# Making an edge network's second layer inside the destination sort instead of in the front end

### Which function is being tuned?

```python
h = jnp.maximum(_layernorm(x, axis=-1), 0.0)
# first layer, with row, col = src, dst
W_k = ssp(edge_attr @ wk1_w + wk1_b) @ wk2_w + wk2_b      # ssp(x) = softplus(x) - log 2
keys_j = W_k[:, None, :] * h_keys[col] @ wkl_w + wkl_b
qk = jnp.sum(queries_i * keys_j, -1) / jnp.sqrt(jnp.float32(DK))
...                                                       # softmax of qk over the edges of one row
W_v = ssp(edge_attr @ wv1_w + wv1_b) @ wv2_w + wv2_b
msg_j = W_v[:, None, :] * h_values[col] @ wvl_w + wvl_b
aggr = jax.ops.segment_sum(alpha[:, :, None] * msg_j, row, num_segments=N).reshape(N, HID)
x = x + ...                                               # dense part and layer norm
# second layer: graph attention over the same edges, batch norm, a dense network
```

### What was edited?

The front end now ends with two passes of VectorE over `E.X` in place, one for each part that Ln finishes; the 26 chunks with `W2` are gone, and `W2` and its bias live on into the sort. In the sort, ScalarE copies the group of `E.X` to `ssp` one group ahead; TensorE adds, into the columns 128 to 383 of the PSUM bank `wide`, the bias (one product with a row of ones) and two products of 128 columns with `W2`; ScalarE's payload copy reads that PSUM instead of `E.X`. The turned node block moves from the bank that this now uses into the bank of the tables' products. With it the turn moves from the second group of step it - 1 to the first group of step it, after the wait `s_rest`; ScalarE's copies of the turned block follow the payload of that group, and copy `E.h0T` first.

```diff
--- before.py
+++ after.py
@@ -390,7 +390,8 @@
         self.M = sb(n + "_hM", [B, 512], F32)
         both = ps(n + "_hps", [P, 2 * B], F32)
         self.ps, self.ramp = both[0:B, 0:B], both[:, B:2 * B]
-        self.psb = ps(n + "_hpsb", [B, 512], F32)
+        wide = ps(n + "_hpsb", [P, 512], F32)
+        self.psb, self.psX = wide[0:B], wide[:, P:3 * P]
         self.oh_ready = sem(n + "_hoh_ready")
         self.counted = sem(n + "_hcounted")
         self.done = sem(n + "_hdone")
@@ -599,8 +600,8 @@
         self.t2 = sb("t_t2", [B, 2 * 68], BF16)
         self.WKV = sb("t_WKV", [B, 2 * B], F32)
         self.WQ = sb("t_WQ", [B, 68], F32)
-        self.ps = ps("t_ps", [P, 2 * B + 2 * 68], F32)
-        self.psT = psT
+        both = ps("t_ps", [P, 2 * B + 2 * 68 + P], F32)
+        self.ps, self.psT = both[:, 0:2 * B + 2 * 68], both[:, 2 * B + 2 * 68:]
         names = ("x", "zero", "var", "sq", "sd", "w", "wc", "M", "q", "h", "hs", "T", "hT", "tab", "t1", "rest", "t2", "third", "taken")
         (self.s_x, self.s_zero, self.s_var, self.s_sq, self.s_sd, self.s_w, self.s_wc, self.s_M, self.s_q, self.s_h, self.s_hs,
          self.s_T, self.s_hT, self.s_tab, self.s_t1, self.s_rest, self.s_t2, self.s_third, self.s_taken) = (sem("t_" + k) for k in names)
@@ -662,6 +663,7 @@
 def tables_tensor_turn(nc, pe, E, T, it):
 
     pe.wait_ge(T.s_hs, it + 1)
+    pe.wait_ge(T.s_rest, it + 1)
     pe.sem_inc(T.s_taken, 1)
     nc.tensor.transpose(T.psT[0:B, 0:P], T.hs[:, :], E.ident[:, :]).then_inc(T.s_T, 1)
 
@@ -670,9 +672,9 @@
 
     act.wait_ge(T.s_T, it + 1)
     turned = T.psT[0:B, 0:P].rearrange("p (j c) -> p j c", j=2)
+    nc.scalar.activation(E.h0T[:, bass.ds(it * P, P)], T.psT[0:B, 0:P], ACT.Copy)
     nc.scalar.activation(T.hT1[:, :], T.psT[0:B, 0:P], ACT.Copy)
     nc.scalar.activation(T.hT2[:, :, :, :], bc(turned[:, :, None, :], [B, 2, 2, B]), ACT.Copy).then_inc(T.s_hT, 1)
-    nc.scalar.activation(E.h0T[:, bass.ds(it * P, P)], T.psT[0:B, 0:P], ACT.Copy)
 
 
 def tables_tensor_products(nc, pe, T, it):
@@ -2196,24 +2198,22 @@
...
-        psW = [pst(f"e_psW{k}", [P, CW]) for k in (0, 1)]
+        psW = pst("e_psW", [P, P])
-        W2 = tmp("W2", [P, P])
+        W2, b2 = E.W2, E.b2
-        b2 = tmp("b2", [P, P])
-        ssp = E.x1_all[:, 0:2 * CW].rearrange("p (k c) -> p k c", k=2)
-        s_at, s_T, s_Tc, s_N, s_Nc, s_exp, s_ln, s_ssp, s_W, s_Wc, s_b, s_taken = (
-            sem("e_" + k) for k in ("at", "T", "Tc", "N", "Nc", "exp", "ln", "ssp", "W", "Wc", "b", "taken"))
+        s_at, s_T, s_Tc, s_N, s_Nc, s_exp, s_ln, s_b, s_taken = (
+            sem("e_" + k) for k in ("at", "T", "Tc", "N", "Nc", "exp", "ln", "b", "taken"))

@@ -2327,20 +2327,10 @@
                 histogram_close(nc, H)
                 wide_base_tensor(nc, pe, E, H)
                 pe.wait_ge(s_w, 16 * 4 * G)
-                nc.tensor.matmul(psW[0][:, 0:P], E.ones[:, :], W2[:, :], start=True, stop=True).then_inc(s_b, 1)
+                nc.tensor.matmul(psW[:, :], E.ones[:, :], W2[:, :], start=True, stop=True).then_inc(s_b, 1)
                 pe.wait_ge(s_Tc, n + 2)
                 pe.wait_ge(s_Nc, n + 2)
                 pairs_tensor(nc, pe, E, H, Q)
-                with pe.Fori(0, n // 2) as it:
-                    for par in (0, 1):
-                        c1 = two(it, par)
-                        pe.wait_ge(s_ssp, c1)
-                        pe.wait_ge(s_Wc, c1)
-                        pe.sem_inc(s_taken, 1)
-                        for q in range(NG):
-                            ins = nc.tensor.matmul(psW[par][:, q * P:(q + 1) * P], ssp[:, par, q * P:(q + 1) * P],
-                                                   W2[:, :], start=True, stop=True)
-                        ins.then_inc(s_W, 1)
 
             @block.scalar
             def _(act):
@@ -2421,9 +2411,8 @@
                 wide_base_vector(nc, dve, E, H, link, E.T0D[:, :], E.blkD[:, :])
                 pairs_vector_masks(nc, dve, E, H, Q, link)
                 dve.wait_ge(s_b, 1)
-                link(nc.vector.scalar_tensor_tensor(b2[:, :], psW[0][:, 0:P], -float(np.log(2.0)), b2[:, :],
+                link(nc.vector.scalar_tensor_tensor(b2[:, :], psW[:, :], -float(np.log(2.0)), b2[:, :],
                                                     ALU.mult, ALU.add))
-                dve.sem_inc(s_Wc, 2)
                 dve.wait_ge(s_src, 64)
                 split_keys(nc, link, E.key0[:, 0, 0:NT0], idx[:, 0], E.hiS0[:, :], E.loS0[:, :], ti)
                 link(nc.vector.tensor_copy(E.identb[:, :], E.ident[:, :]))
@@ -2437,23 +2426,10 @@
                 link(nc.vector.tensor_copy(E.iotab[:, :], E.iota[:, 0:B]))
                 link(nc.vector.tensor_scalar(E.notafter[:, :], E.after[:, :], -1.0, None, ALU.add))
                 pairs_vector_list(nc, dve, E, Q, link)
-                done = 0
-                for k, pairs in enumerate((n // 4, n // 2)):
+                for k, c in enumerate(cuts):
                     dve.wait_ge(s_ln, k + 1)
-                    with dve.Fori(done, pairs) as it:
-                        for par in (0, 1):
-                            c = at_chunk(it, par)
-                            dve.wait_ge(s_Wc, two(it, par))
-                            nc.vector.scalar_tensor_tensor(ssp[:, par], E.X[:, c], 0.0, U_[:, c], ALU.max,
-                                                           ALU.add).then_inc(s_ssp, 1)
-                        for par in (0, 1):
-                            dve.wait_ge(s_W, two(it, par))
-                            nc.vector.tensor_tensor(
-                                E.X[:, at_chunk(it, par)].rearrange("p (q c) -> p q c", q=NG),
-                                psW[par][:, :].rearrange("p (q c) -> p q c", q=NG),
-                                bc(b2[:, None, :], [P, NG, P]), ALU.add).then_inc(s_Wc, 1)
-                    done = pairs
-                dve.wait_ge(s_Wc, n + 2)
+                    last = nc.vector.scalar_tensor_tensor(E.X[:, c], E.X[:, c], 0.0, U_[:, c], ALU.max, ALU.add)
+                link(last)
 
 
 def phase_sort_dst(nc, E, a, sem):
@@ -2471,7 +2447,7 @@
         Q = (NT0 + 2 * GS) // 4
         keys = tmp("keysD", [P, 2, NT0 + 2 * GS], BF16)
         HS = Hist(nc, tmp, pst, sem, "S", NT0)
-        T = Tables(nc, E, tmp, pst, sem, HS.psb)
+        T = Tables(nc, E, tmp, pst, sem)
         s_norm = sem("t_norm")
         with ExitStack() as st2:
             flat = st2.enter_context(nc.sbuf_tensor("flatD", [Q, 4, P], BF16))
@@ -2510,7 +2486,8 @@
         R = Rank(nc, tmp, pst, sem, "RD", HS.ramp)
         s_hz = sem("s_hzS")
         pay = tmp("payD", [P, 2, GS, E.RD], F32)
-        s_link, s_pay, s_taken = sem("s_linkD"), sem("s_payD"), sem("s_takenD")
+        ssp = tmp("sspD", [P, GS * W], F32)
+        s_link, s_pay, s_taken, s_ssp, s_X = (sem(k + "D") for k in ("s_link", "s_pay", "s_taken", "s_ssp", "s_X"))
         with nc.Block() as block:
             @block.sync
             def _(sp):
@@ -2527,39 +2504,54 @@
                 pe.wait_ge(s_hz, 1)
                 histogram_open(nc, pe, HS)
 
-                def both(it, counted, made, turned):
+                def payload(it, par):
+                    pe.wait_ge(s_ssp, nth(it, par))
+                    if par or not isinstance(it, int) or it:
+                        pe.wait_ge(s_pay, nth(it, par, 0))
+                    nc.tensor.matmul(HS.psX, E.ones[0:1, :], bc(E.b2[0:1, None, :], [1, 2, P]), start=True, stop=False)
+                    for q in (0, 1):
+                        last = nc.tensor.matmul(HS.psX[:, q * P:(q + 1) * P], ssp[:, q * P:(q + 1) * P], E.W2[:, :],
+                                                start=False, stop=(q == 1))
+                    last.then_inc(s_X, 1)
+
+                def both(it, counted, made):
                     def first():
+                        payload(it, 0)
                         if counted:
                             histogram_group(nc, pe, HS, it * 2 - 1, 1)
+                        if made:
+                            tables_tensor_turn(nc, pe, E, T, it)
 
                     def second():
+                        payload(it, 1)
                         histogram_group(nc, pe, HS, it * 2, 0)
-                        if turned:
-                            tables_tensor_turn(nc, pe, E, T, it + 1)
 
                     rank_tensor_group(nc, pe, E, R, it, 0, first)
                     if made:
                         tables_tensor_products(nc, pe, T, it)
                     rank_tensor_group(nc, pe, E, R, it, 1, second)
 
-                tables_tensor_turn(nc, pe, E, T, 0)
-                both(0, False, True, True)
-                with pe.Fori(1, T.n - 1) as it:
-                    both(it, True, True, True)
-                both(T.n - 1, True, True, False)
+                both(0, False, True)
+                with pe.Fori(1, T.n) as it:
+                    both(it, True, True)
                 for it in range(T.n, n):
```

(25 more changed lines are left out.)

### What did one profiled run look like?

The page is one execution under the profiler, slowest core; times in us unless marked ns, Lnnn a source line. Parts: engine busy times, 40 slices in busy tenths (PEclk is TensorE's granted clock), DMA queues, the critical chain, the costliest instruction groups (busy, mean ns, idle before and its releaser), DMA issues. The chain is left out here.

```text
span 3065.8 us, 47305 instructions
## 1 busy us (share of the span) xinstructions
PE 1982.9 (65%) x12997; PEld 1368.1 (45%) x12998; DVE 1672.6 (55%) x3692; ACT 551.5 (18%) x1243; POOL 1311.3 (43%) x1330
## 2 busy tenths in 40 slices
PE   7747666665367777774774674433644756988997
PEld 3434333432244444443663663323534645764333
DVE  5667666665366666664886654444355566642001
ACT  4603323322011111111330001000000000022221
POOL 2107777777177777772000000777777730000000
PEclk9975555555576666665555875555555555589998
DMA  9961111111333333332550841653333431210000
GB/s 142 266 173 44 37 39 39 38 41 28 144 102 98 101 101 101 100 99 87 160 160 7 273 144 13 171 136 80 100 84 95 103 60 41 61 33 0 0 0 10
DMA packets 142999, 269.19 MB, mean 88 GB/s; under 512 B 50539, under 2 KB 57459, under 8 KB 142692
## 3 DMA queue, kind: packets, MB, share of 16 engines
q1 hardware_dynamic: 83428, 158.27, 18.5%
q0 software_dynamic: 50944, 90.02, 12.8%
q10 hardware_dynamic: 8576, 20.29, 1.7%
HBM read 176.44 MB, written 93.60 MB: 88 GB/s over the span
## 5 line engine op out<-in xcount | busy, mean ns | idle before, releaser
L1626 POOL DMA_INDIRECT y_g<-table,srcI x440 | 434.9, 989 | 237.1 <-issue 133.6
L920 POOL DMA_INDIRECT by_src<-payS,RS_row x440 | 434.2, 987 | 205.0 <-issue 139.0
L2627 POOL DMA_INDIRECT by_dst<-payD,RD_row x416 | 403.1, 969 | 192.1 <-issue 129.4
L1729 PE MATMUL y_ps<-rows,y_val 128*128 x1248 | 285.7, 420 | 60.9 <-DVE y_val L1862 58.5
L1729 PEld LDWEIGHTS y_ps<-rows,y_val 128*128 128x128 f32 x1248 | 272.0, 330 | 96.0 <-issue 96.0
L846 PE MATMUL psKV<-scratch,ohDT 128*128 x1320 | 180.7, 282 | 77.5 <-DVE payS L894 77.5
L1862 DVE SCALAR_TENSOR_TENSOR y_val<-y_nodes,keyD,y_lg 128x128 f32 x624 | 170.9, 346 | 107.4 <-issue 107.4
L846 PEld LDWEIGHTS psKV<-scratch,ohDT 128*128 128x128 bf16 x1320 | 136.0, 104 | 139.2 <-issue 104.3
L2065 PE MATMUL d_ps<-d_hn,d_w1T 128*128 128x448 f32 x448 | 184.1, 557 | 17.8 <-ACT d_hn L2110 17.8
L1381 POOL MEMSET scratch<- 1x3200 f32 x1 | 2.8, 2757 | 400.9 <-POOLq L1228 400.9
L208 PE MATMUL RS_psP<-RS_ohlo,RS_ohhi 128*128 128x512 f16 x448 | 98.0, 389 | 79.6 <-DVE RS_ohlo L195 79.6
(11 more groups left out here) (566 smaller groups left out, 4104.3 us busy)
## 6 DMA issues: line engine op xcount, KB each, us to landing
by_src<-unset POOLq DMA_DIRECT2D x8, 3770.0 KB
l_rows<-by_src SPq DMA_DIRECT2D x58, 520.0 KB, 3.5
a_rows<-by_src SPq DMA_DIRECT2D x58, 520.0 KB, 4.4
rows<-by_dst_h SPq DMA_DIRECT2D x78, 292.0 KB
by_dst_h<-y_g ACTq DMA_DIRECT2D x55, 292.0 KB, 2.3
RS_line<-line_src SPq DMA_DIRECT2D x57, 256.0 KB, 3.3
lineD<-line_dst SPq DMA_DIRECT2D x57, 256.0 KB, 3.5
y_line<-line_dst SPq DMA_DIRECT2D x57, 256.0 KB, 3.5
```

Source lines behind the costliest of these rows:

```text
L920: nc.gpsimd.indirect_dma_start(out=E.ss_rows, out_offset=bass.IndirectOffsetOnAxis(ap=R.row[:, par, j:j + 1], axis=0), in_=pay[:, par, j, ...
L1626: nc.gpsimd.indirect_dma_start(out=g[:, par, j, :], out_offset=None, in_=E.table1, in_offset=bass.IndirectOffsetOnAxis(ap=E.srcI[:, i * GS ...
L1729: nc.tensor.matmul(psA[u][:, bass.ds(at[WIN + j], 1), 0:V], val[:, u, j], rows[:, u, bass.ds(at[j], 1), 0:V], start=False, stop=False)
L2627: nc.gpsimd.indirect_dma_start(out=E.sd_rows, out_offset=bass.IndirectOffsetOnAxis(ap=R.row[:, par, j:j + 1], axis=0), in_=pay[:, par, j, ...
```

### How fast was the old version?

| | before |
|---|---|
| median of three runs | 3071.98 us (3069.98 to 3073.11) |
| profiled execution, its own time | 3067.57 us |
| span of its profile | 3065.8 us |
| mean granted TensorE clock | 0.639 |
| TensorE matmul busy | 1982.9 us (65%) |
| VectorE busy | 1672.6 us (55%) |
| ScalarE busy | 551.5 us (18%) |
| GpSimd busy | 1311.3 us (43%) |

### What was expected?

The prediction took the VectorE and TensorE ping-pong to bound the front end's close and GpSimd's scatters to pace the sort loop. Terms: -33 + 8 + 7 = -18 us, giving 3,054 us, range 3,034 to 3,092.

### Did it help?

New time over old: 1.0056, so slower.

| | before | after |
|---|---|---|
| median of six runs each | 3072.35 us (3067.49 to 3074.01) | 3085.36 us (3084.14 to 3088.46) |
| ratio to before | 1 | 1.0056, interval 1.0045 to 1.0066 |
| profiled execution, its own time | 3067.57 us | 3086.09 us |
| span of its profile | 3065.8 us | 3084.3 us |
| mean granted TensorE clock | 0.639 | 0.665 |

What follows compares the result with a forecast made beforehand.

Steps and rivals of the forecast that it cites:

- 33 us from the front end: Front end's second layer: bias additions, waits and 26 pieces give way to two passes of 14.3 us; ends 33 us earlier.
- 8 us given back there: End of the front end: table filling on full DMA engines runs on under the node feature loads, costing 8 us.
- 7 us lost in the sort: Sort loop: the TensorE and ScalarE chain makes a pair take 20.4 to 21 us, some 7 us over 25 pairs.
- the added products fit into TensorE's idle time: Sort: about 2 us of added products per group at half clock fit, as TensorE is busy 67 of 100 us.
- the way that the forecast hoped: Sort: the chain of 21 to 23 us per pair at clock 0.53 shortens if denser work raises the clock.
- the bad case of 23 us per pair: Sort: clock stays at half, chain takes 23 us per pair, 65 us lost, time 3,112 us; slower was given 0.25.

### Why was the prediction wrong?

The forecast was 18 us faster: 33 us from the front end, 8 us given back there, 7 us lost in the sort. The kernel became 0.56% slower. Up to the last scatter of the sort the same three terms measured 2.8 us gained, 0.5 us given back and 14.8 us lost, which is 12.5 us slower.

**The step that failed is the first: that the front end ends when VectorE is done.** VectorE did get done 33.3 us earlier (192.8 to 159.5 us), by the two passes of 6.6 and 7.6 us that the forecast had put at 14.3 us. But the next stage starts when all engines have closed the front end's block, and GpSimd, which fills the table `by_src` there, closes it only when its drain behind that fill is over. The drain ended at 197.7 us in the kernel before and at 194.9 us in the kernel after; the next stage started 0.3 us behind it each time, so it moved by 2.8 us and not by 33. Those 2.8 us are the queue's own: the last piece of the fill was issued 1.7 us earlier and drained in 1.1 us less. The chunks that the change took away did not end the stage at all: VectorE had ended 4.7 us ahead of the drain already. The row with which GpSimd's drain began at 172.7 us and took 24,987 ns was in the trace of the kernel before. That this is the cause was shown by moving three eighths of the fill out of the front end into the sort: then the drain ended at 151.2 us, VectorE was the last at 157.0, and the next stage started at 157.2 instead of 195.2 us. The same move in the kernel before brought the next stage forward by only 5.7 us, since there VectorE's chunks hold the front end to 192 us. With the fill moved in both kernels the change is worth 15.5 us (3066.12 against 3081.61) when ScalarE issues it, and 15.1 us (3054.32 against 3069.41) when SyncE issues it in small pieces. So it is the fill that turned a gain of about 15 us into a loss.

**The full DMA engines were seen and read the wrong way.** The DMA share of 1.01 in the last 48 us of the front end was taken as a burden for the loads of the next stage, which were to run beside the fill (8 us). As the kernel stands nothing follows until the drain is over, so there was little to collide with: from the next stage's start to the first scatter it took 36.4 us before and 36.9 us after. Only with a part of the fill issued by ScalarE at the head of the sort was there such a collision, and it cost more than 8 us: the same way took 57.6 us in the changed kernel.

**The loss in the sort was of the forecast kind, and twice its size.** Forecast: the added products fit into TensorE's idle time, but the node block, now turned behind the payload of its own pair of groups, holds TensorE at the tables' products; 20.4 to 21 us per pair, 7 us in all. Measured: 549.1 against 534.3 us from first to last scatter, so 21.1 us per pair (549.1 by 26) and 14.8 us in all, with TensorE standing 3.5 us per pair for ScalarE's copy. With the tables' products put into the second group, and all else as changed, the loop took 532.9 us and the whole kernel 0.9994 of the kernel before. So the added products, some 2 us per group, cost the loop nothing in that place, as forecast, and the place of the tables' products costs the 15 us. Both numbers that the forecast set against each other were a little off: the scatters pace a pair at 20.55 us (534.3 by 26), where it had read 20.4, and the circle through TensorE and ScalarE takes 21.1, where its 7 us go with about 20.7. The loss is the small difference of the two, which is why it doubled.

With both losses taken away at once, three eighths of the fill issued by ScalarE in the sort and the tables' products in the second group, the changed kernel took 3049.76 us, where the kernel before with the same fill took 3081.61: 31.9 us, nearly all that VectorE's earlier end had promised.

**The clock went the way that the forecast hoped.** The granted clock from 300 to 700 us rose from 0.51 (TensorE busy 266 of 400 us) to 0.63 (310 us), a mix of its two levels, 1.2 and 2.4 GHz; the bad case of 23 us per pair did not come. Busy time alone does not order the clock: with the tables' products in the second group TensorE was busy 326 us at 0.60. In the trace of the kernel after, TensorE was busy without a break from 490 to 498 us at 0.50 and stood at 1.00 from 499 us; a group's eight count products then took 1.15 us at 500.3 us. The next group's eight took 2.10 us at 510.5 us, at 0.50 again, 1.5 us behind a stand of 3.25 us. The Trainium skill's page "TensorE: Matmul & The Clock Gate" says under "What's actually happening" that the slow level is the default and that activity lifts it. The rise from 0.50 to 1.00 behind that unbroken work agrees with it.

**The time within the range was luck.** The measured 3085.36 us lies within the stated 3,034 to 3,092 us, but the forecast's way to a slower kernel was a clock that stays at half and a loop of 23 us per pair, and neither came.

**What stays open.** The last scatter is 12.5 us later, while the ratio means about 17 us. The stages behind the sort hold the same work in every kernel that was run, and from the last scatter to the first product of the dense part they took 2024.8 us in the profile before, 2032.0 after, and 2025.7 to 2033.4 in others; what moves them was not found.

### What carries over to other kernels?

Before a stage is shortened, look at which engine closes it: at the line of the block, the drains of the engines tell who is last, and an engine that has long issued its last DMA can still be the one (here GpSimd, which issued it at 171.0 us and was done at 194.9). Where the transfers close a stage, taking work from a compute engine gains little, as here, where VectorE's 33.3 us brought the next stage forward by 2.8. It helped to move transfers that nobody needed yet into a stage where the DMA engines have room (share 0.16 in the sort). Spread over the loop in small pieces they left the first scatter 33 us earlier; issued as three large ones at its head they took back 20.7 of the 38 us by which the next stage had come forward. When work is moved behind a wait in a loop that runs on several engines, add up the whole circle, since an engine with a third of its time idle, as TensorE here, can still be held by one result that used to be made a step ahead.

### What was not expected of the hardware?

GpSimd did not get through the end of the block while its DMA transfers were under way: its drain took 25.0 us before and 23.9 us after, where the DMA engines' share fell from 0.98 (185 to 190 us) to 0.14 (190 to 195 us) as it ended, and 15.0 us with three eighths of `by_src`'s fill moved. An engine that issues DMAs onto a full queue can stand long at the issue: ScalarE's three of 3,770 KB each took 27.4 us to issue (0.4, 12.1 and 14.8 us), while 22 smaller ones of SyncE, spread over the loop, took 0.4 us each.
